# Order of TensorE's work in an attention step: where the value products stand

**Trace summary.** How to read it: one execution, slowest core, us unless ns; L and a number is a source line. 1 busy time by engine, 2 the same in 40 slices (tenths; PEclk the granted TensorE clock), 3 DMA queues, 4 the chain that set the end, 5 groups by cost and what they waited for, 6 DMA issues and landing times.

```text
span 1710.6 us, 27466 instructions
## 1 busy us (share of the span) xinstructions
PE 1451.7 (85%) x10140; PEld 527.9 (31%) x10140; DVE 1224.0 (72%) x2972; ACT 987.0 (58%) x1193; POOL 374.5 (22%) x791
## 2 busy tenths in 40 slices
PE   2688888888888889878989978999899998998495
PEld 1133323333221112322323333433233332343354
DVE  2577878778799988778866758888788897821242
ACT  2137665665677776565676545556766665675032
POOL 5231003402410000231320320123311032011505
PEclk9569988989899999899999989999999998999688
DMA  3534121131131111021112111011021100000000
GB/s 109 129 95 119 26 55 29 30 94 39 23 98 24 24 25 39 22 77 37 22 37 83 45 24 24 6 43 22 19 82 28 37 13 21 3 5 9 22 1 12
DMA packets 61077, 70.63 MB, mean 41 GB/s; under 512 B 18768, under 2 KB 33040, under 8 KB 60944
## 3 DMA queue, kind: packets, MB, share of 16 engines
q1 hardware_dynamic: 60944, 68.90, 16.1%
HBM read 35.97 MB, written 32.77 MB: 40 GB/s over the span
## 4 chain that ended last, share of the span: by engine, by line
PE 64%; DVE 16%; ACT 7%; POOL 5%; issue 4%; SPq 2%; DMA 2%; POOLq 0%; ACTq 0%; DVEq 0%
PE PS L477 21%; PE PS L437 13%; DVE mx L630 9%; PE PS L453 8%; PE PS L562 7%; PE PS L573 7%; ACT hT L869 3%; PE PS L496 2%; DVE bnst L641 2%; SPq L1057 1%; PE PS L415 1%; PE PS L460 1%; ACT part L833 1%; PE PS L502 1%; DMA K<-k_st 1%
## 5 line engine op out<-in xcount | busy, mean ns | idle before, releaser
L805 ACT ACTIVATE PR<-PS 128x1024 f32<-128x1024 f32 (+3 forms) x896 | 804.3, 932 | 383.6 <-PE PS L453 251.5
L630 DVE TENSOR_REDUCE mx<-PS 128x1 f32<-128x512 f32 x1280 | 811.2, 684 | 167.1 <-PE PS L437 166.3
L437 PE MATMUL PS<-K,Q 48*128 48x512 bf16 (+3 forms) x1792 | 451.1, 380 | 110.8 <-DVE mx L630 59.3
L477 PE MATMUL PS<-PR,vsb 128*32 128x512 f32 (+3 forms) x3584 | 453.7, 579 | 0.1
L453 PE MATMUL PS<-Q,K 51*128 51x512 bf16 (+3 forms) x1792 | 392.3, 375 | 57.4 <-ACT hT L869 24.8
L437 PEld LDWEIGHTS PS<-K,Q 48*128 48x128 bf16 x1792 | 121.2, 95 | 602.2 <-DVE mx L630 378.3
L627 DVE CUSTOM_DVE_ANT_0 masked<-PS,causal 128x384 bf16<-128x384 f32 (+3 forms) x512 | 228.1, 487 | 109.7 <-PE PS L437 107.7
L869 ACT ACTIVATE hT<-PS,b 128x512 f32<-128x512 f32 x128 | 88.0, 688 | 148.0 <-PE PS L562 148.0
L898 POOL CAST mparts<-nm 128x32 bf16<-128x32 f32 x32 | 6.8, 211 | 722.1 <-DVE nm L634 722.1
L453 PEld LDWEIGHTS PS<-Q,K 51*128 51x128 bf16 x1792 | 90.9, 95 | 215.8 <-issue 70.7
L757 DVE SCALAR_TENSOR_TENSOR acc<-PS,wt,acc 128x128 f32<-128x128 f32 x256 | 77.5, 344 | 107.8 <-PE PS L573 103.1
(11 more groups left out here) (110 smaller groups left out, 876.2 us busy)
## 6 DMA issues: line engine op xcount, KB each, us to landing
q_st<-part SPq DMA_DIRECT2D x48, 256.0 KB, 3.4
k_st<-part SPq DMA_DIRECT2D x48, 256.0 KB, 4.0
Q<-q_st SPq DMA_DIRECT2D x64, 192.0 KB, 3.6
K<-k_st SPq DMA_DIRECT2D x64, 192.0 KB, 4.5
o_st<-OS SPq DMA_DIRECT2D x256, 18.0 KB
oT<-o_st SPq DMA_DIRECT2D x8, 512.0 KB, 4.6
X<-in_L_attn_x_dram SPq DMA_DIRECT2D x4, 512.0 KB, 5.2
out_dram<-acc SPq DMA_DIRECT2D x8, 256.0 KB, 2.3
```

What stands on the lines that cost most here:

```text
L437: nc.tensor.matmul(bank[:, 0:width], q[rows, g, qt * P:(qt + 1) * P], k[rows, g, half * CH:half * CH + width], start=True, stop=True).then ...
L477: ins = nc.tensor.matmul(PS[32 * h:32 * h + 32, AC, o:CH], vsb[j % VRING][:, kt, 9 * head:9 * head + 32], PR[t % PRING][:, h, o:CH], start ...
L630: V.tensor_reduce(top, bank[:, 0:width], AX.X, ALU.max, negate=True).then_inc(narrow_taken, 1)
L805: A.activation(PR[t % PRING][:, 2 * g:2 * g + 2, o:CH], PS[:, bank:bank + 2, o:CH], ACT.Exp).then_inc(wide_taken, 1)
```

**Timings so far.**

| | before |
|---|---|
| median of 3 runs, us | 1717.21 (1712.7 to 1721.95) |
| profiled execution: time / span, us | 1712.84 / 1710.6 |
| mean granted TensorE clock | 0.927 |
| PE busy / DVE busy / ACT busy, us | 1451.7 / 1224.0 / 987.0 |
| chain that ended last: PE / DVE / ACT | 64% / 16% / 7% |
| idle before the score line (L453), PE, us | 57.4 |
| idle before the row line (L437), PE, us | 110.8 |

**Task.**

```python
# x: (4, 1024, 128); a = layernorm(x)
q, k, v = a @ Wq + bq, a @ Wk + bk, a @ Wv + bv      # 16 query heads of 8; first layer: 4 kv heads
s = einsum('bghnd,bmhd->bghnm', q / 8**0.5, k)       # first layer: causal mask; second layer: none
o = einsum('bghnm,bmhd->bghnd', softmax(s), v)
# first layer:  x = x + layernorm(layernorm(o)*g+b @ Wo + bo)
# second layer: y = ln1(src + o @ Wo + bo); 8 experts of 128-256-128, relu, top 2 by softmax gates
#               x = x + layernorm(ln2(y + moe(y)))
```

**Modification.** In every step the call of `values(t - 1)` moves from behind `scores(t + 1, 1)` to ahead of it. The order of a step was scores 0, row pair, scores 1, values, row pair, side pieces; it becomes scores 0, row pair, values, scores 1, row pair, side pieces. The other engines' programs and the numbering of the rings stay as they are.

```diff
                     scores(t + 1, 0)
                 if rows:
                     row_pair(t, 0)
+                if 1 <= t <= LAST:
+                    values(t - 1)
                 if -1 <= t < LAST - 1:
                     scores(t + 1, 1)
-                if 1 <= t <= LAST:
-                    values(t - 1)
                 if rows:
                     row_pair(t, 2)
                 for piece in side(t):
```

**Forecast.** TensorE was taken to set the pace in the expert stretch, with VectorE pacing some steps. Of 45.7 us of score waits about 25 us would be saved: 1717 - 25 = 1692 us, range 1670 to 1716.

**After the run.** Change in run time: -3.4%.

| | before | after |
|---|---|---|
| median, us | 1718.16 (1712.7 to 1721.95) | 1660.67 (1647.85 to 1665.25) |
| profiled execution: time / span, us | 1712.84 / 1710.6 | 1662.66 / 1660.4 |
| PE busy / DVE busy / ACT busy, us | 1451.7 / 1224.0 / 987.0 | 1442.6 / 1223.9 / 995.1 |
| idle before the score line, PE, us | 57.4 | 8.8 |

The time after is 0.9656 of the time before, 95% interval 0.9595 to 0.9717: 3.4% faster, about 57 us.

The account below looks back on a forecast made before the run.

Parts of the forecast that it names:

- The mechanism forecast: Score line, group 1 behind wide side pieces: value products ahead delay it about 1.06 us, past the relu, removing the 0.31 us wait.
- Some would come back at the next step's first group: Group 0 behind a wide side piece waits for group 1's later exponential: at worst 0.33 us, likely near zero.
- I take a bit over half of 45.7 us, about 25 us: Whole kernel: of the score line's 45.7 us of waits, about 25 us is saved, giving 1692 us.
- The discount: Where VectorE's row maxima pace the step, a wait taken from TensorE only lengthens its wait for VectorE; about 25 of 45.7 us kept.
- the sum: Score line's waits on wide side pieces: 24.8 us in 79 times on hT plus 20.9 us in 24 on part, 45.7 us.
- The way to slower that the forecast named: VectorE's pace swallows all; 79 steps wait 0.33 us ahead of group 0: 26 us, 1743 us; slower by over 0.5%: 0.11.

**Why the forecast had the cause right and the size wrong.**

**The cause of the outcome.** The kernel became faster, 1718.16 to 1660.67 us, because TensorE hardly stops any more (8.8 us in place of 57.4) ahead of the second group of scores while ScalarE empties a wide side piece (an expert's relu, a projection) from the ring of two slots in PSUM. The value products, whose input was long ready, run in that time. This is shown, not only argued: with the new order only in the 132 steps of 446 that follow such a piece the kernel took 1647.45 us (ratio 0.961, 0.9554 to 0.9666), the whole gain; with it only in the others 1723.55 us (ratio 1.005, 1.0018 to 1.0083), no gain.

**The mechanism forecast: right.** The forecast said that the second group waited 24.8 us for hT (the relu's result) and 20.9 us for part (that of a projection), and that with 1.06 us of value products ahead of it each wait would be over. After, 0.9 and 2.8 us are left. With the relu cut to a quarter of its columns in the old order, the hT wait alone went (24.8 to 2.1 us) and the kernel took 1688.91 us against the 1713.24 us of the kernel before run beside it.

**Some would come back at the next step's first group, 0.33 us at worst, likely near zero: right behind a relu, less so behind a projection.** The scores' wait for exponentials rose from 1.5 to 3.8 us in the whole span. Over 72 steps behind a relu the time between the two row pairs fell by 30.3 us and that from step to step by 27.7, so 0.04 us a step came back. Over the 24 behind a projection it was 21.2 and 17.0 us, 0.17 us a step; there the next projection, which the forecast did not name, waited for an exponential (3.4 us in 11 waits).

**The failed step: "I take a bit over half of 45.7 us, about 25 us".** The discount was for VectorE, whose pace was to swallow part of the saving. It swallowed nothing that shows: TensorE's waits for VectorE's row maxima stayed (59.3 and 12.8 us before, 58.2 and 11.5 after), while VectorE's own idle ahead of them fell from 167.1 to 129.4 us. The saving lies where expert and projection pieces stand, and there VectorE had slack: from 1100 to 1400 us, where 39 of 84 steps follow a wide side piece, TensorE waited 4.3 us for row maxima before, and VectorE was busy for 248.6 us of it before and 264.2 after, as the steps followed each other faster. From 400 to 700 us, where TensorE waited 27.1 us for row maxima, only 7 of 103 steps follow such a piece, so there was little wait to lose. The forecast itself began with TensorE setting the pace in the expert stretch; the discount, taken from VectorE's sums over the whole span (811.2 us busy, 167.1 us idle), went against that.

**The second shortfall: the sum was too small before the discount.** It left out the rarer wide pieces (transposes): of the score line's 57.4 us of idle, 55.2 us was for side pieces of all kinds, and the 57.4 fell to 8.8 us, by 48.6 instead of 45.7. And a stop costs more than its idle row. Between two row pairs of one step 2.00 us passed in the old order, 1.53 in the new, where the row showed 0.30 us of idle. A pair of score matmuls is drawn 0.38 us long, but the next pair starts 0.23 us after it when the stream goes on; idle is counted only from the drawn end, so the last 0.15 us before a stop stand as busy. In the profile of the kernel with the order swapped only behind side pieces this is seen in the whole: the span is 63.5 us shorter (1710.6 to 1647.1), of which 17.6 us are less TensorE busy (1451.7 to 1434.1) at the same number of matmuls. 17.6 over 132 steps is 0.13 us a step, near that 0.15. How much of the 17.6 is the granted clock, 0.927 against 0.928 on average, was not separated; but counted within steps, between the row pairs of the 112 steps behind a wide side piece, the full change took away 62.8 us where idle fell by 46.0, again 0.15 us a step.

The Trainium skill, "TensorE: Matmul & The Clock Gate", section "Step-by-step: what each phase is for", describes that the drain of one matmul overlaps the fill of the next in a stream; the 0.23 us from start to start against 0.38 us drawn agrees. "Perfetto Trace Analysis" of the Trainium skill, section "Tensor Engine Instruction (MATMUL, LD_WEIGHTS)", says that a matmul's end is estimated and not observed. Idle that is counted from such an end need not be the whole cost of a stop, and in this trace it is not (0.47 us between the row pairs against 0.30 of idle).

**The way to slower that the forecast named** (VectorE swallows all, and each of the 79 steps gets 0.33 us at its first group, 1743 us) did not occur in either half.

**What to carry to other kernels.**

On an engine that works in program order, place work whose inputs are long ready directly ahead of the instruction that waits, even if that instruction comes later by the length of the work: here the scores' consumer, ScalarE, was busy for 58% of the span and took the later start. Moving the work only where the wait was brought all of the gain, and moving it elsewhere made the kernel 0.5% slower, with small new waits. Size a wait by the distance between the same two instructions with and without it, since TensorE's idle row leaves out the end of the stream, and take a discount for another engine only from the stretch in which the wait stands.

**What was not expected of the hardware.**

A matmul stream that stops for 0.30 us lost 0.47 us between fixed points (2.00 to 1.53 us). And the profiled execution of the changed kernel ran at a granted clock of 0.85 between 100 and 250 us, where before had 0.92; from its first value products to those 48 steps on 131.1 us passed, against 123.7 before. This does not go with the order: in the same stretch the old order with the shorter relu had 0.87 (128.6 us), and the new order with the shorter relu 0.95 (122.3 us). What set the lower clock was not tried.
